# Loading adjacency rows in four shorter runs, and summing the rows of three chunks on GpSimd

### What is the reference?

```python
# layer 0: Chebyshev, three products with adj
T_curr = L_tilde @ x
...
T_next = 2.0 * (L_tilde @ T_curr) - T_prev
...
# layer 1: one more product, and row sums of adj
u_comm = Wt @ XB - jnp.sum(Wt, axis=1, keepdims=True) * XB
...
# layer 2: every edge weighs by its rank, counted from the right end of its row
mask = (adj != 0).astype(support.dtype)
rank = jnp.cumsum(mask, axis=1)
deg = rank[:, -1:]
k = jnp.minimum(deg, float(MAX_NEIGH))
pos = rank - (deg - k)
w = mask * jnp.where(pos > 0, DECAY ** (k - pos), 0.0)
out = w @ support + bias
```

### What was edited?

Each row block lies in HBM as four runs of 128 x 832 floats (3328 bytes for a partition) where it was one of 128 x 3328, and every load of rows asks for four pieces a partition. GpSimd sums the rows of products 0, 2 and 4 (the sums count zeros and are turned round at the end), with two instructions a step where VectorE has one; VectorE keeps products 1, 3, 5, 6 and 7. TensorE, VectorE and GpSimd wait for a chunk's load semaphores themselves, where GpSimd passed arrivals on. ScalarE's copy of a product comes after at most three stores of counts and ahead of `store_base`. VectorE takes 8 of the 13 steps of product 7's sums in iteration 7, where it took 4.

```diff
+RUNS = 4
+SUMMED_BY_POOL = (0, 2, 4)
...
+        pool_zeros, pool_acc = (cst[:, 384 * n:384 * (n + 1)].bitcast(BF16) for n in range(2))
+        def summed(n):
+            by_pool = n in SUMMED_BY_POOL
+            before = sum((v in SUMMED_BY_POOL) == by_pool for v in range(n))
+            return (rp if by_pool else rs), ROW_STEPS * before
+        def sums_ready(eng, n):
+            signal, before = summed(n)
+            eng.wait_ge(signal, before + ROW_STEPS)
+        def chunk_in(eng, rnd, c):
+            for s in range(CHUNKS[c][0], sum(CHUNKS[c])):
+                eng.wait_ge(ld[s], 16 * (rnd + 1))
...
-                    sp.dma_start(a_flat[:, s], a_blocks[h * HB + s]).then_inc(ld[s], 16)
+                    sp.dma_start(a_runs[:, s], a_rows[h * HB + s]).then_inc(ld[s], 16)
...
             for c in range(NC):
                 sp.wait_ge(prod, c + 1)
-                sp.wait_ge(rs, ROW_STEPS * (c + 1))
+                sums_ready(sp, c)
                 load_rows(c, 0)
...
         def _(pool):
-            with pool.Fori(0, 5) as g:
-                for s in SLOT_ORDER:
-                    pool.wait_ge(ld[s], 16 * g + 16)
-                    pool.sem_inc(arrived, 1)
+            for n in SUMMED_BY_POOL:
+                c = n % NC
+                s0, cnt = CHUNKS[c]
+                before = summed(n)[1]
+                chunk_in(pool, n // NC, c)
+                w = 2 * cnt * P
+                acc, mask = (ap[:, 0:w].rearrange("p (s w) -> p s w", s=cnt) for ap in (pool_acc, pool_zeros))
+                for k in range(PAIRS):
+                    if before + k:
+                        pool.wait_ge(rp, before + k)
+                    a = a_flat[:, s0:s0 + cnt, 2 * k * P:(2 * k + 2) * P]
+                    if k == 0:
+                        pool.tensor_scalar(acc, a, 0.0, None, ALU.is_equal).then_inc(rp, 1)
+                    else:
+                        pool.tensor_scalar(mask, a, 0.0, None, ALU.is_equal).then_inc(pm, 1)
+                        pool.wait_ge(pm, SUMMED_BY_POOL.index(n) * (PAIRS - 1) + k)
+                        pool.tensor_tensor(acc, acc, mask, ALU.add).then_inc(rp, 1)
...
+                pool.tensor_tensor(split(row_sums[n % 4], cnt), acc[:, :, 0, :], acc[:, :, 1, :], ALU.add).then_inc(rp, 1)
...
+                pool.tensor_scalar(sums, sums, -1.0, float(NB), ALU.mult, ALU.add).then_inc(rp, 1)
...
             def counts_after(n):
-                pe.wait_ge(rs, ROW_STEPS * (n + 1))
+                sums_ready(pe, n)
...
-                if 3 <= n <= JOBS + 1:
+                store_codes(n, slice(0, 3))
+                to_sbuf(n, c, CHUNKS[c])
+                if 3 <= n <= JOBS:
                     store_base(n - 3)
+                if n == JOBS:
+                    store_base(n - 2)
                 if n == JOBS + 1:
-                    store_codes(n, slice(0, 2))
                     store_base(n - 2)
-                    store_codes(n, slice(2, -3))
-                else:
-                    store_codes(n, slice(None, -3))
-                to_sbuf(n, c, CHUNKS[c])
-                store_codes(n, slice(-3, None))
+                store_codes(n, slice(3, None))
...
-                if n == 0:
-                    count_rows(0, range(PAIRS))
-                    fold_rows(0)
...
-                if 1 <= n < 2 * NC - 1:
+                if 1 <= n < 2 * NC - 1 and n not in SUMMED_BY_POOL:
                     count_rows(n, range(PAIRS))
                     fold_rows(n)
                 if n == 2 * NC - 1:
-                    count_rows(n, range(0, 4))
+                    count_rows(n, range(0, 8))
                 if n == 2 * NC:
-                    count_rows(n - 1, range(4, PAIRS))
+                    count_rows(n - 1, range(8, PAIRS))
...
+    a_blocks = np.ascontiguousarray(a_blocks.transpose(0, 2, 1, 3))
```

More of the change, by code:

```diff
@@ L184, in gnn_kernel @@
         a_flat = slots[:, :].rearrange("p (s w) -> p s w", s=HB)
+        a_runs = slots[:, :].rearrange("p (s q w) -> p s q w", s=HB, q=RUNS)
+        a_rows = a_blocks.rearrange("b q p w -> b p q w")
         xt_sb = slots[0:D + 1, XT_SLOT * SLOT:(XT_SLOT + 1) * SLOT]
@@ L346, in gnn_kernel @@
         spl_rdy = sem("split_ready")
-        rs = sem("row_sums_ready")
+        rs = sem("row_sums_ready_vector")
+        rp = sem("row_sums_ready_pool")
+        pm = sem("pool_zeros_ready")
         after = sem("counts_after_done")
@@ L425, in _ @@
                     sp.wait_ge(xw_ps, len(XW_GROUPS))
-                sp.dma_start(a_flat[:, s], a_blocks[HB + s]).then_inc(ld[s], 16)
+                sp.dma_start(a_runs[:, s], a_rows[HB + s]).then_inc(ld[s], 16)
                 if n == 1:
@@ L443, in _ @@
                 if c < 2:
-                    sp.wait_ge(rs, ROW_STEPS * (NC + c + 1))
+                    sums_ready(sp, NC + c)
                 else:
@@ L486, in _ @@
             load_codes(0, 1)
-            sp.dma_start(a_flat[:, SLOTS6 - 1], a_blocks[SLOTS6 - 1]).then_inc(ld[SLOTS6 - 1], 16)
+            sp.dma_start(a_runs[:, SLOTS6 - 1], a_rows[SLOTS6 - 1]).then_inc(ld[SLOTS6 - 1], 16)
             sp.wait_ge(prod, 8 * NC)
@@ L500, in _ @@
                 sp.wait_ge(a_used, t - 1)
-                src = a_blocks[0:FULL6 * STEP6].rearrange("(t b) p w -> t p b w", b=STEP6)
-                sp.dma_start(wide[:, t % 2].rearrange("p (b w) -> p b w", b=STEP6), src[t]).then_inc(ld6, 16)
+                src = a_blocks[0:FULL6 * STEP6].rearrange("(t b) q p w -> t p (b q) w", b=STEP6)
+                sp.dma_start(wide[:, t % 2].rearrange("p (b w) -> p b w", b=STEP6 * RUNS), src[t]).then_inc(ld6, 16)
                 sp.wait_ge(ld6, 16 * t - 16)
@@ L505, in _ @@
             sp.wait_ge(a_used, FULL6 - 1)
-            sp.dma_start(a_flat[:, 0:REST6, :] if FULL6 % 2 == 0 else a_flat[:, STEP6:STEP6 + REST6, :],
-                         a_blocks[FULL6 * STEP6:NB].rearrange("b p w -> p b w")).then_inc(ld6, 16)
+            first = 0 if FULL6 % 2 == 0 else STEP6
+            sp.dma_start(slots[:, first * SLOT:(first + REST6) * SLOT].rearrange("p (b w) -> p b w", b=REST6 * RUNS),
+                         a_blocks[FULL6 * STEP6:NB].rearrange("b q p w -> p (b q) w")).then_inc(ld6, 16)
             sp.wait_ge(ld6, 16 * (FULL6 - 1))
@@ L546, in rows_in @@
         def rows_in(t):
-            first = 5 * HB + SLOTS6
+            first = SLOTS6
             return first if isinstance(t, int) and t == 0 else t + (first - 1)
@@ L571, in _ @@
         def _(pool):
-            with pool.Fori(0, 5) as g:
-                for s in SLOT_ORDER:
-                    pool.wait_ge(ld[s], 16 * g + 16)
-                    pool.sem_inc(arrived, 1)
+            for n in SUMMED_BY_POOL:
[15 more added lines that the diff above has]
+                        pool.tensor_tensor(acc, acc, mask, ALU.add).then_inc(rp, 1)
+                pool.wait_ge(rp, before + PAIRS)
+                if n >= 4:
+                    pool.wait_ge(after, n - 3)
+                acc = pool_acc[:, 0:w].rearrange("p (s u w) -> p s u w", s=cnt, u=2)
+                pool.tensor_tensor(split(row_sums[n % 4], cnt), acc[:, :, 0, :], acc[:, :, 1, :], ALU.add).then_inc(rp, 1)
+                pool.wait_ge(rp, before + PAIRS + 1)
+                sums = row_sums[n % 4][:, 0:cnt * P]
+                pool.tensor_scalar(sums, sums, -1.0, float(NB), ALU.mult, ALU.add).then_inc(rp, 1)
             for s in (3, 4, 5, 6, 7, 0, 1, 2):
@@ L613, in _, with product @@
                 last.then_inc(xw_ps, 1)
-            def product(n, c, chunk, all_arrived, operand, order, ready, between):
+            def product(n, c, chunk, loads, operand, order, ready, between):
                 s0, cnt = chunk
-                pe.wait_ge(arrived, all_arrived)
+                chunk_in(pe, loads, c)
                 pe.wait_ge(y_rdy, n + 1)
@@ L672, in _ @@
                         between[6] = lambda n=n: counts_after(n - 2)
-                    product(n, c, CHUNKS[c], k * HB + CUM[c], blocks(X0), first_half + second_half, {}, between)
+                    product(n, c, CHUNKS[c], k, blocks(X0), first_half + second_half, {}, between)
             for p, src, order in ((1, T1, second_half + first_half), (2, X0, first_half + second_half)):
@@ L682, in _ @@
                             between[6] = lambda n=n: counts_after(n - 2)
-                        product(n, c, CHUNKS[c], k * HB + (p * HB + CUM[c]), blocks(src), order,
+                        product(n, c, CHUNKS[c], k + p, blocks(src), order,
                                 chunks_ready(op_r, 2 * NC * (p - 1)) if c == 0 and k == 0 else {}, between)
@@ L735, in _ @@
                     between[4] = lambda: back(6 * NC - 1, NC - 1, turns[2])
-                product(m + 6 * NC, c, CHUNKS[c], 4 * HB + (CUM[c] if k else 0),
-                        blocks(T1), second_half + first_half,
+                product(m + 6 * NC, c, CHUNKS[c], 3 + k, blocks(T1), second_half + first_half,
```

(17 more changed lines are left out.)

### What does the profiler show before the change?

One profiled execution on the slowest core, in us unless ns is written; L12 is line 12 of the kernel. 1 busy time (PEld: TensorE's weight loads), 2 busy tenths in 40 slices (PEclk: granted clock), 3 DMA queues, 4 the chain that ended last, 5 costly groups with the idle time before them and its releaser, 6 DMA issues.

```text
span 815.2 us, 9925 instructions
## 1 busy us (share of the span) xinstructions
PE 654.6 (80%) x3440; PEld 277.2 (34%) x3456; DVE 613.7 (75%) x1268; ACT 337.5 (41%) x380; POOL 148.1 (18%) x130
## 2 busy tenths in 40 slices
PE   5598885886959969698999967777179999998771
PEld 5233332333324433244444423333132332332230
DVE  0669999964758757885854778786867888888967
ACT  0100000034546534454542557754155555555352
POOL 0000000000000000000000000000038888786650
PEclk9989998898979979999999999999599999999995
DMA  8999960399542993727199996300001774474001
GB/s 328 426 426 425 426 254 2 124 407 385 205 163 77 396 424 148 296 76 278 34 416 425 424 424 253 136 1 1 5 1 32 305 314 187 189 316 168 0 1 44
DMA packets 33008, 182.29 MB, mean 224 GB/s; under 512 B 4539, under 2 KB 18811, under 8 KB 21243
## 3 DMA queue, kind: packets, MB, share of 16 engines
q1 hardware_dynamic: 16828, 170.12, 51.1%
q10 hardware_dynamic: 16128, 11.51, 4.3%
HBM read 169.26 MB, written 12.35 MB: 223 GB/s over the span
## 4 chain that ended last, share of the span: by engine, by line
PE 40%; DVE 33%; DMA 14%; issue 5%; ACT 5%; POOL 1%; ACTq 1%; DVEq 0%; POOLq 0%; SPq 0%
PE banks L628 12%; DVE banks L1267 11%; DMA codes<-work 10%; PE banks L796 9%; DVE slots L1369 4%; PE banks L838 4%; PE banks L839 4%; DMA codes<-cst 3%; DVE work L1317 2%; ACT work L948 2%; PE banks L753 2%; PE banks L760 2%; DVE slots L1634 1%; PE banks L611 1%; ACT cst L948 1%
## 5 line engine op out<-in xcount | busy, mean ns | idle before, releaser
L628 PE MATMUL banks<-slots,work 128*64 128x384 f32 (+1 forms) x1664 | 323.9, 543 | 14.0 <-issue 8.7
L599 POOL TENSOR_TENSOR slots<-slots 128x512 f32<-128x512 f32 (+1 forms) x126 | 147.9, 1204 | 641.4 <-DVE slots L1634 641.3
L628 PEld LDWEIGHTS banks<-slots,work 128*64 128x64 f32 x1664 | 120.0, 144 | 185.3 <-issue 175.2
L1317 DVE SCALAR_TENSOR_TENSOR work<-slots,work 128x384 uint8<-128x384 f32 (+1 forms) x205 | 121.0, 590 | 55.9 <-ACT work L948 21.1
L1068 ACT ACTIVATE slots<-banks,cols 128x1024 f32<-128x1024 f32 (+1 forms) x91 | 95.7, 1054 | 87.0 <-PE banks L839 68.9
L1267 DVE SCALAR_TENSOR_TENSOR banks<-slots,banks 128x768 f32<-128x768 f32 (+1 forms) x96 | 98.7, 1028 | 3.3
L796 PE MATMUL banks<-slots,work 128*64 128x512 f32 (+1 forms) x364 | 93.1, 592 | 1.4 <-POOL slots L599 1.4
L948 ACT ACTIVATE work<-work,cols 128x768 uint8<-128x768 uint8 (+1 forms) x60 | 60.1, 1002 | 60.9 <-DMA codes<-work 28.3
L929 ACT COPY work<-banks 128x384 f32<-128x384 f32 (+1 forms) x32 | 16.2, 506 | 147.4 <-PE banks L628 64.2
L986 ACT ACTIVATE slots<-slots,cols 128x1152 uint16<-128x1152 uint8 x54 | 64.8, 1248 | 28.1 <-PE banks L760 28.1
L1634 DVE SCALAR_TENSOR_TENSOR slots<-slots,banks 128x1024 f32<-128x1024 f32 (+1 forms) x63 | 71.3, 1139 | 6.3 <-ACT slots L1068 5.5
(11 more groups left out here) (182 smaller groups left out, 509.9 us busy)
## 6 DMA issues: line engine op xcount, KB each, us to landing
slots<-a_blocks SPq DMA_DIRECT2D x73, 1664.0 KB, 17.1
slots<-a_blocks SPq DMA_DIRECT2D x4, 6656.0 KB, 18.9
slots<-codes SPq DMA_DIRECT2D x6, 672.0 KB, 18.5
codes<-work ACTq DMA_DIRECT2D x41, 96.0 KB, 7.8
slots<-codes SPq DMA_DIRECT2D x6, 624.0 KB, 14.2
codes<-cst ACTq DMA_DIRECT2D x37, 96.0 KB, 9.0
slots<-a_blocks SPq DMA_DIRECT2D x1, 3328.0 KB, 11.7
codes<-work ACTq DMA_DIRECT2D x19, 128.0 KB, 1.7
```

Source lines behind the costliest of these rows:

```text
L599: pool.tensor_tensor(s, s, a6(t % 2, 2 * h + u, cnt), ALU.mult).then_inc(mul_p, 1)
L628: last = pe.matmul(banks[side * D:(side + 1) * D, c % 2, 0:cnt * P], operand[:, order[at], :], a_slot[:, s0:s0 + cnt, order[at], :], start ...
L1317: dve.scalar_tensor_tensor(split(counts[pair % 3][:, u * w:(u + 1) * w], cnt), a_slot[:, s0:s0 + cnt, NB - 1 - (2 * i + u), :], 0.0, split ...
```

### What were the times without the change?

| | |
|---|---|
| time, median of three | 813.18 us (813.07 to 816.93) |
| profiled execution, its own time | 817.02 us |
| span of the profiled execution | 815.2 us |
| TensorE matmul busy | 654.6 us (80%) |
| VectorE busy | 613.7 us (75%) |
| ScalarE busy | 337.5 us (41%) |
| GpSimd busy | 148.1 us (18%), all but 0.5 us of it after 600 us |
| chain that ended last, by engine | PE 40%; DVE 33%; DMA 14%; issue 5%; ACT 5%; POOL 1% |
| one load of a row block (1664 KB), issue to landing | 17.1 us, median of 73 |
| one store of counts, 96 KB, issue to landing | 7.8 and 9.0 us, medians of 41 and 37 |
| one store of counts, 128 KB, issue to landing | 1.7 us, median of 19 |

### What did the forecast say?

VectorE's counting steps bound the kernel until about 160 us, stores of counts from 160 to 240 us. A 25 us gain less 5 us in pass one, about 20 us, gave 793 us, range 774 to 814.

### What happened to the run time?

Run time went up by 2.2%.

| | before | after |
|---|---|---|
| time, median | 813.12 us (810.49 to 816.93, 4 runs) | 831.94 us (830.49 to 832.42, 4 runs) |
| ratio, 95% interval | | 1.0225 (1.0182 to 1.0268) |
| span of the profiled execution | 815.2 us | 830.4 us |
| VectorE busy | 613.7 us | 574.2 us |
| GpSimd busy | 148.1 us | 294.1 us |

The change made the kernel 18.8 us slower; the forecast was 793 us. VectorE did lose 39.5 us of work, about the 38 us of the forecast.

The account below looks back on a forecast made before the run.

Parts of the forecast that it names:

- GpSimd needs about 38 us a chunk: In pass one, GpSimd's 13 steps a chunk, at 1.8 us with two inputs and 1.1 us with one, take some 38 us.
- the forecast's own sum: Over the whole kernel: 25 us gained less 5 us lost in pass one, about 20 us.
- The forecast's worst case: In pass one, GpSimd needs 50 us a chunk; product 6 waits until 173 us instead of 138, giving 828 us.
- VectorE bound pass one, and 38 us would leave it: Until about 160 us VectorE's 0.97 us counting steps bound; moving three chunks takes 3 x 13 x 0.97 = 38 us off it.
- The third sum alone holds TensorE, and pass one ends 5 us later: GpSimd's third sum holds TensorE inside product 6; pass one gains nothing and ends some 5 us later.
- the forecast's 99 us: In pass one, the predicted end of GpSimd's second chunk, which delays a reload by some 7 us.
- the forecast's 138 us: In pass one, the predicted end of GpSimd's third chunk, for which TensorE waits inside product 6.
- Shorter runs let the stores of counts through, about 25 us: From 160 to 240 us, stores pass between 3328 bytes of rows instead of 13312, gaining about 25 of 27 us.
- several times: From 160 to 240 us, the predicted shrinking of a count store's wait, with such stores taking 13.0 to 15.0 us before.
- The earlier copies help to collect it: ScalarE's earlier copies help to gain the about 25 us from 160 to 240 us; no size of their own.

### Why was the prediction wrong?

**The main cause.** The kernel became slower because GpSimd took 51 us for the row sums of one chunk (the counts of nonzeros in the rows that one product streams), and three such chunks in a row, from 23.9 to 177 us, set the pace of pass one, products 0 to 7. With those sums put back on VectorE and all else of the change left in, the kernel took 786.95 us, where the whole change took 831.94 us and the kernel before 813 us. With GpSimd's sums shortened by 29.9 us in all, by leaving some blocks out of them, it took 802.85 us, 29.1 us less: the sums' end moved the kernel's end nearly one for one.

**GpSimd needs about 38 us a chunk: wrong, the mis-sized term, and the step that failed.** Two-input work was priced well (1.8 us forecast, 1.64 us measured), but the compare with one input was guessed at 1.1 us and took 2.13 us. No row of the trace before had such an instruction; a bound from the nearest row, the two-input 1.8 us, would have given 13 x 3.6 = 47 us a chunk, and by the forecast's own sum some 819 us. The forecast's worst case, 50 us a chunk and 828 us, is what happened. At 38 us a chunk the three sums would have ended 9 us sooner than in the kernel with the shortened sums, which took 41 us a chunk and 802.85 us; one for one that makes about 794 us, near the 793 us forecast. This is an estimate and was not run.
The Trainium skill's page "GPSIMD Engine Reference", section "Engine selection", calls work with one input roughly line-rate and with two inputs about twice as slow as on VectorE. This trace disagrees on the first: the one-input compare from f32 to bf16 took 2126 ns, longer than the two-input bf16 addition of the same size (1635 ns) and than VectorE's counting step of that size (961 ns).

**VectorE bound pass one, and 38 us would leave it: right, but not what decides.** VectorE's busy time fell from 613.7 to 574.2 us. The work went to an engine that needs 3.76 us (2126 and 1635 ns) for a step that VectorE did in 0.97 us, and TensorE consumes the sums in the middle of products 2, 4 and 6, in its own order. About 10 us of VectorE's relief showed, right behind pass one: the changed kernel was 54 us behind the one with all sums on VectorE at product 7 and 44 us behind at product 8.

**The third sum alone holds TensorE, and pass one ends 5 us later: wrong on the holds, and too small.** The forecast saw one hold, in product 6, and one reload of a slot late by 7 us. In the profile the first sum held product 2 for 12.8 us, the second product 4 for 29.3 us, the third product 6 for 26.7 us; and SyncE's queue, in order too, issued no load between 50 us and the end of the first sum at 75 us. The hold in product 4 could be read ahead: the kernel before took that sum at 85.08 us, 14 us before the forecast's 99 us. With the sums shortened to 41 us a chunk TensorE was still held in all three places (4.1, 19.2 and 16.7 us). But the earlier holds do not add to the last: pass one ended 19 us after TensorE had the third sum, in the changed kernel (177.01 to 196.15 us) and in the one with the shortened sums (147.18 to 166.19 us). From the forecast's 138 us that makes 157 us, an estimate, 11 us later than the 145.77 us of the kernel before and not 5.
Without TensorE's holds, but with the reloads still behind the sums, the kernel took 806.66 us: 25 of the 45 us went with the holds, and 20 us stayed with the late reloads and the last sum.

**Shorter runs let the stores of counts through, about 25 us: right, and a little larger.** The four runs alone took the kernel before from 812.81 to 782.5 us, 30 us. ScalarE's waits for stored stages between 140 and 400 us fell from 48.3 to 3.3 us, and the stores' median landing from 7.8 and 9.0 us to 5.9 us. These medians mix stores with and without rows beside them; from 150 to 200 us, with rows loading most of the time, 9.7 and 12.1 us became 6.5 and 6.1 us. So "several times" was too much for the landing, but nearly all of ScalarE's waits for them went. The forecast placed 27 us of TensorE's lost time between 160 and 240 us; the trace before shows 20.8 us there, and another 6.8 us in one wait that ended at 295 us. The price is small: with rows loading all the time the DMA moved 404 GB/s instead of 426 between 45 and 105 us. The queue's packets and megabytes, before and with the four runs alone:

```profile
q1 hardware_dynamic: 16828, 170.12, 51.1%
```

```profile
q1 hardware_dynamic: 51772, 170.12, 56.1%
```

The Trainium skill's page "DMA: Bandwidth & Descriptors", section "Queues, rings and completion order", says that each DMA engine goes round its queues packet by packet. The rows fit that: the packets of the row queue rose from 16828 to 51772 for the same 170.12 MB, and the stores beside them landed sooner. That nothing but the packets' size did it is not shown, since the layout in HBM changed with it.

**The earlier copies help to collect it: not borne out.** ScalarE's new order alone made 817.23 us of 812.81 us (ratio 1.0041, 1.0007 to 1.0076). The wait for copies fell by 17 us and came back as waits for VectorE's base counts and for rows. What the new order is worth beside the shorter runs was not run by itself, nor were the direct waits for loads and the moved steps of product 7; all that was left of the change without the GpSimd sums (786.95 us) is not faster than the runs alone (782.5 us). That the forecast's 25 us and the 26 us of all these parts agree is therefore partly luck: the runs gave 30 us, and the rest took 4 us back.

### What carries over to other kernels?

Before work moves to a slower engine, find every consumer of its result and the place in that consumer's order, and sum the slow engine's time to each of them: here both TensorE's own order and the reload queue waited for every sum. An operation that no row shows is better priced by the dearest near row than by a hoped-for discount, and even that can be too little: here 1.8 us, where 2.13 us was measured. Split a change into parts: the piece that was worth 30 us, shorter row loads that let another queue's small stores pass, was hidden by one that cost 45 us.

### What did the runs show that was not expected?

GpSimd's compare of 768 f32 elements into bf16 with one input (2126 ns) is slower than its addition of two bf16 inputs (1635 ns). Neither GpSimd nor VectorE slowed the other down that the rows show: the compare took 2126 to 2127 ns in all 36 cases, though VectorE was busy 14.55 of 15 us from 150 to 165 us and idle from 105 to 120 us, and VectorE's counting step stayed at a median of 961 ns, with GpSimd beside it and without. GpSimd's compare (shortest, median, longest ns), then VectorE's step in the changed kernel and with all sums on VectorE:

```profile
L612 POOL TENSOR_SCALAR cst<-slots x36: 2126/2126/2127, 26.1 to 171.5; 128x768 bf16<-128x768 f32 x36
```

```profile
L1312 DVE SCALAR_TENSOR_TENSOR banks<-slots,banks x60: 954/961/1229, 51.0 to 201.6; 128x768 f32<-128x768 f32 x36, 128x1024 f32<-128x1024 f32 x24
L1312 DVE SCALAR_TENSOR_TENSOR banks<-slots,banks x96: 952/961/1230, 25.3 to 160.5; 128x768 f32<-128x768 f32 x72, 128x1024 f32<-128x1024 f32 x24
```

TensorE was slower right behind each of GpSimd's holds: the 44 instructions of the product that followed each took 8.78, 9.70 and 8.90 us together, where the same 44 took 7.32 us in product 7, without a hold (at 188.91 us). Its granted clock was 0.50, the lower level of 1.2 GHz, from 105 to 120 us, when it was idle, and from 165 to 180 us.
